# Last exponential of four attentions in two parts, and hyperbolic maps with both exponentials in one activation

**Profile.** How to read it: one execution, slowest core, us unless ns; L and a number is a source line. 1 busy time by engine, 2 the same in 40 slices (tenths; PEclk the granted TensorE clock), 3 DMA queues, 4 the chain that set the end, 5 groups by cost and what they waited for, 6 DMA issues and landing times.

```text
span 198.3 us, 4051 instructions; the slowest of 8 cores (197.0 to 198.3 us)
## 1 busy us (share of the span) xinstructions
PE 170.7 (86%) x1509; PEld 100.7 (51%) x1526; DVE 118.8 (60%) x322; ACT 125.7 (63%) x215; POOL 81.2 (41%) x194
## 2 busy tenths in 40 slices
PE   7999889879796989999889995879389989998983
PEld 2466566668565555444358553424145645443552
DVE  5698887762254798873273467414646987830341
ACT  3276788457545668778257797976447398794450
POOL 8068888139890163238910006739200332210000
PEclk9999999999999999999999999999958999999999
DMA  5852000029985200000000000039000000000001
GB/s 89 200 157 15 3 5 4 6 85 245 207 193 157 107 0 3 0 0 5 2 2 3 0 0 0 3 112 128 0 0 3 3 0 0 3 3 3 0 0 33
DMA packets 7715, 8.82 MB, mean 44 GB/s; under 512 B 3465, under 2 KB 5705, under 8 KB 7689
## 3 DMA queue, kind: packets, MB, share of 16 engines
q1 hardware_dynamic: 6473, 5.88, 12.3%
q0 software_dynamic: 992, 2.36, 5.8%
q10 hardware_dynamic: 224, 0.26, 0.7%
HBM read 7.48 MB, written 0.98 MB: 43 GB/s over the span
## 4 chain that ended last, share of the span: by engine, by line
PE 59%; DVE 26%; ACT 10%; issue 4%; DVEq 0%
PE ps L680 11%; DVE mx L1457 9%; PE ps L634 5%; PE ps L607 5%; ACT probs L1167 5%; PE ps L482 4%; PE ps L795 3%; PE ps L1015 3%; PE ps L847 2%; PE ps L622 2%; PE ps L648 2%; PE ps L719 2%; PE ps L853 2%; PE ps L863 1%; PE ps L873 1%
## 5 line engine op out<-in xcount | busy, mean ns | idle before, releaser
L1167 ACT ACTIVATE probs<-ps 128x1024 f32<-128x1024 f32 (+1 forms) x48 | 45.5, 955 | 14.3 <-PE ps L658 8.4
L1457 DVE TENSOR_REDUCE mx<-ps 128x1 f32<-128x512 f32 x64 | 40.3, 685 | 8.7 <-PE ps L607 6.7
L482 PE MATMUL ps<-mask_qk,identb 128*128 128x512 bf16 x92 | 24.9, 401 | 0.6 <-issue 0.5
L607 PE MATMUL ps<-ks_c,qc 128*128 128x512 bf16 x56 | 19.9, 386 | 2.4 <-DVE mx L1457 2.0
L399 POOL CAST nat<-mx 128x4 bf16<-128x4 f32 x16 | 3.2, 201 | 45.5 <-DVE mx L1457 45.5
L680 PE MATMUL ps<-probs,v_c 128*32 128x256 f32 x256 | 19.6, 390 | 1.1 <-ACT probs L1167 1.1
L1473 DVE RECIPROCAL rden<-ps 128x8 f32<-128x8 f32 x20 | 4.1, 205 | 26.1 <-PE ps L795 26.1
L634 PE MATMUL ps<-qc,ks_c 128*128 128x256 bf16 x128 | 19.3, 273 | 0.0
L482 PEld LDWEIGHTS ps<-mask_qk,identb 128*128 128x128 bf16 x97 | 9.8, 103 | 9.1 <-issue 2.3
L634 PEld LDWEIGHTS ps<-qc,ks_c 128*128 128x128 bf16 x128 | 11.3, 98 | 5.1 <-issue 1.6
L680 PE MATMUL ps<-probs,v_a 128*32 128x256 f32 (+1 forms) x192 | 11.1, 350 | 2.1 <-ACT probs L1167 2.0
(11 more groups left out here) (309 smaller groups left out, 380.4 us busy)
## 6 DMA issues: line engine op xcount, KB each, us to landing
chk<-ctx_all SPq DMA_DIRECT2D x1, 1344.0 KB, 16.5
ks_c<-parts_k_c POOLq DMA_DIRECT2D x8, 128.0 KB, 5.0
chk<-x_all SPq DMA_DIRECT2D x1, 1024.0 KB, 8.8
parts_k_c<-parts_ck POOLq DMA_DIRECT2D x2, 384.0 KB, 3.7
f2w<-w_f SPq DMA_DIRECT2D x1, 576.0 KB, 5.0
f1w<-w_f SPq DMA_DIRECT2D x1, 512.0 KB, 6.4
ks_c<-parts_k_c POOLq DMA_DIRECT2D x8, 64.0 KB, 6.7
rows<-bias_rows SPq DMA_DIRECT2D x1, 320.0 KB, 4.7
```

What stands on the lines that cost most here:

```text
L482: nc.tensor.matmul(bank(b), identb[:, :], mask_qk[:, :, :].rearrange("p a b -> p (a b)"), start=True, stop=True)
L607: return nc.tensor.matmul(o, pair_of(h)[base:base + n, qt * P:(qt + 1) * P], k_stack[k][base:base + n, h * SC:(h + 1) * SC], start=True, s ...
L1167: nc.scalar.activation(o[:, :, 0:n], slot[:, :, 0:n], ACT.Exp, scale=SCALE, bias=eps_col[:, 2:3] if c.kind == "hyper" else 0.0).then_inc(A ...
L1457: return nc.vector.tensor_reduce(mx[:, f:f + 1], src, AX.X, ALU.max, negate=True)
```

**Starting point.**

| what | value |
|---|---|
| time, median of 3 (lowest to highest) | 200.13 us (199.85 to 200.17) |
| profiled execution, its own time | 200.1 us |
| its span on the slowest core (8 cores) | 198.3 us (197.0 to 198.3) |
| TensorE matmul busy | 170.7 us, 86% of the span |
| ScalarE busy | 125.7 us, 63% |
| VectorE busy | 118.8 us, 60% |
| chain that ended last, by engine | TensorE 59%, VectorE 26%, ScalarE 10%, issue 4% |

**Reference program.**

```
x = x + causal_differential_attention(layernorm(x))       # a0
x = x + cross_attention(layernorm(x), ctx)                # c0
x = x + binarised_mlp_gelu(layernorm(x))                  # f1
x = x + hyperbolic_attention(layernorm(x))                # a1
x = x + cross_attention_mlp_relu(layernorm(x), ctx)       # c1
x = x + int8_swiglu(layernorm(x))                         # f2

# hyperbolic_attention: v = log_map(origin, x); q, k, vv = projections of v
#                       return project(exp_map(origin, attention(q, k, vv) @ Wo.T))
log_map: sp = clip(x[1:], -8, 8); x0 = sqrt(1 + sum(sp**2) + eps)
         xy = min(-x0, -(1 + eps)); d = max(arccosh(max(-xy, 1 + eps)), 0.001)
         direc = y + xy * x; dn = sqrt(max(inner(direc, direc), eps))
         return d * direc / (dn + eps)
exp_map: v_n = min(sqrt(max(inner(v, v), 0) + eps), 5)
         return cosh(v_n) * x + sinh(v_n) * v / (v_n + eps)
```

**Modification.**

- In every attention the last step's exponential is two activations instead of one: in a cross attention the first and the last 512 columns, in the other two the keys of the first and of the second key tile. The last group's value products wait for the first part, and from the middle key tile on for the second.
- In a cross attention the turn of the third group of four stands behind all products of the last group, and the last group is turned through bank 5 and no longer waits for the normalisation of the group before. The warm-up product ahead of the last turn stays in the hyperbolic attention alone.
- In the logarithmic map both square roots are one activation, the copy of the transposed x stands ahead of it, and an unread logarithm follows it.
- In the exponential map one activation makes the exponentials of `v_n` and of `-v_n`, where a reciprocal made the second; the polynomial for small `v_n` and the reciprocal of the denominator are worked out in another order; unread activations for the exponential and for the root stand ahead of the places where these are used.

```diff
@@ -137,9 +137,10 @@
         if c.kind == "cross":
             late = {0: 1, 1: 1.1} if g == c.groups - 2 else {}
             products += [(first + late.get(kt, kt), g, (kt,)) for kt in range(c.key_tiles)]
-            turns.append((first + c.key_tiles + {1: 2, 2: 1.5}.get(g, 0), g))
+            turns.append((first + c.key_tiles + {1: 2, 2: 3.5}.get(g, 0), g))
         else:
-            products.append((first, g, tuple(range(c.key_tiles))))
+            parts = [(kt,) for kt in range(c.key_tiles)] if g == c.groups - 1 else [tuple(range(c.key_tiles))]
+            products += [(first, g, kts) for kts in parts]
             turns.append((first + 1, g))
     return products, turns
...
@@ -368,6 +369,10 @@
             return (r * c.fills + c.before["fills"], r * c.steps + c.before["steps"], r * c.groups + c.before["groups"],
                     r * c.units + c.before["units"])
+        def exp_base(k, r):
+
+            return counts(k, r)[1] + (r if k == "a0" else ("c0", "a1", "c1").index(k))
+
         def split_max(eng, op, A, c, u, count):
             n = c.unit_cols
@@ -384,6 +389,10 @@
             last = c.kind == "cross" and g == c.groups - 1
             return bank(4 if last else 6)[:, (g % 2) * S:(g % 2 + 1) * S]
+
+        def turn_bank(c, g):
+
+            return 5 if c.kind == "cross" and g == c.groups - 1 else 7
         def pair_of(h):
             return qc[:, (h // 2) * S:(h // 2 + 1) * S]
...
@@ -768,7 +778,7 @@
                     elif what == "products":
                         kts = more[0]
                         if kts[0] == 0:
-                            pe.wait_ge(A["exp"], t0 + (i + 1) * c.spg)
+                            pe.wait_ge(A["exp"], e0 + (i + 1) * c.spg)
                             if i == 0 and k == "c0":
                                 pe.wait_ge(flag_of["gram"], 2)
                             if i == 0:
@@ -779,21 +789,23 @@
                                 pe.wait_ge(A["av_ev"], g0 + i - 1)
                             if c.kind == "cross" and i == c.groups - 1:
                                 pe.wait_ge(A["s_max"], f0 + c.fills)
+                        if i == c.groups - 1 and kts[0] == c.key_tiles // 2:
+                            pe.wait_ge(A["exp"], e0 + c.steps + 1)
                         last = value_products(k, i, kts)
                         if kts[-1] == c.key_tiles - 1:
                             last.then_inc(A["av"], 1)
                     else:
-                        if i == c.groups - 1 and k != "a0":
+                        if i == c.groups - 1 and k == "a1":
                             keep_warm(1, 2)
                         pe.wait_ge(A["av_ev"], g0 + i + 1)
                         if max_turned:
                             pe.wait_ge(A["m_ev"], max_turned)
-                        if turned:
+                        if turned and turn_bank(c, i) == 7:
                             pe.wait_ge(A["o_nrm"], turned)
                         turned += 1
                         for qt in range(TILES):
-                            last = nc.tensor.transpose(bank(7)[:, qt * P:(qt + 1) * P], av_sb[:, i % 2, qt * P:(qt + 1) * P],
-                                                       ident)
+                            last = nc.tensor.transpose(bank(turn_bank(c, i))[:, qt * P:(qt + 1) * P],
+                                                       av_sb[:, i % 2, qt * P:(qt + 1) * P], ident)
                         last.then_inc(A["o_tp"], 1)
             def tail_pe(k, r=0):
@@ -1164,8 +1176,13 @@
                         slot = ps[:, 2 * (i % 2):2 * (i % 2) + 2, :]
                         o = probs[:, i % c.ring, :].rearrange("p (a n) -> p a n", a=2)
                         n = S + P if c.kind == "causal" else 512
-                        nc.scalar.activation(o[:, :, 0:n], slot[:, :, 0:n], ACT.Exp, scale=SCALE,
-                                             bias=eps_col[:, 2:3] if c.kind == "hyper" else 0.0).then_inc(A["exp"], 1)
+                        pieces = [(o[:, :, 0:n], slot[:, :, 0:n])]
+                        if i == c.steps - 1:
+                            pieces = [(o[:, a], slot[:, a]) if c.kind == "cross" else (o[:, :, at:to], slot[:, :, at:to])
+                                      for a, (at, to) in enumerate(((0, S), (S, n)))]
+                        for to, what_in in pieces:
+                            nc.scalar.activation(to, what_in, ACT.Exp, scale=SCALE,
+                                                 bias=eps_col[:, 2:3] if c.kind == "hyper" else 0.0).then_inc(A["exp"], 1)
                         if k == "a0" and r == 0 and i in (2, 3):
                             n = (i - 2) * FH1
                             act.wait_ge(ld["weights"], 16 * 3)
@@ -1218,15 +1235,15 @@
             def hyper_in_act():
-                for i, (fn, o, s, bias) in enumerate(((ACT.Sqrt, 1, 0, eps_col[:, 1:2]), (ACT.Sqrt, 4, 3, 0.0),
-                                                      (ACT.Sqrt, 9, 8, 0.0), (ACT.Ln, 6, 5, 0.0))):
-                    if i == 0:
-                        space_norms_act(xn, 1, 1)
-                    else:
-                        act.wait_ge(hyp["v"], i + 2)
-                    nc.scalar.activation(tok[:, o, :], tok[:, s, :], fn, bias=bias).then_inc(hyp["e"], 1)
-                    if i == 2:
-                        xT_act("a1")
+                space_norms_act(xn, 1, 1)
+                nc.scalar.activation(tok[:, 1, :], tok[:, 0, :], ACT.Sqrt, bias=eps_col[:, 1:2]).then_inc(hyp["e"], 1)
+                xT_act("a1")
+                act.wait_ge(hyp["v"], 4)
+                nc.scalar.activation(tok[:, 5:7, :], tok[:, 3:5, :], ACT.Sqrt).then_inc(hyp["e"], 1)
+
+                nc.scalar.activation(unread[:, 0:1], eps_col[:, 1:2], ACT.Ln)
+                act.wait_ge(hyp["v"], 5)
+                nc.scalar.activation(tok[:, 8, :], tok[:, 7, :], ACT.Ln).then_inc(hyp["e"], 1)
             def hyper_out_act():
                 T, base = tail["a1"]
@@ -1234,13 +1251,15 @@
                 for j in range(TILES):
                     nc.scalar.activation(sq[:, j, 1:D], bank(1)[:, j * P + 1:(j + 1) * P], ACT.Square, accum_out=tok[:, 0, j:j + 1])\
                         .then_inc(hyp["e"], 1)
-                for i, (fn, o, s, bias) in enumerate(((ACT.Sqrt, 2, 1, 0.0), (ACT.Exp, 4, 3, 0.0),
-                                                      (ACT.Sqrt, 1, 0, eps_col[:, 1:2]))):
-                    if i == 2:
-                        space_norms_act(y_sb, 8, 11)
-                    else:
-                        act.wait_ge(hyp["v"], 6 + i)
-                    nc.scalar.activation(tok[:, o, :], tok[:, s, :], fn, bias=bias).then_inc(hyp["e"], 1)
+                act.wait_ge(hyp["v"], 6)
+                nc.scalar.activation(tok[:, 2, :], tok[:, 1, :], ACT.Sqrt).then_inc(hyp["e"], 1)
+
+                nc.scalar.activation(unread[:, 1:2], eps_col[:, 0:1], ACT.Exp)
+                act.wait_ge(hyp["v"], 8)
+                nc.scalar.activation(tok[:, 4:6, :], tok[:, 2:4, :], ACT.Exp).then_inc(hyp["e"], 1)
+                nc.scalar.activation(unread[:, 2:3], eps_col[:, 0:1], ACT.Sqrt)
+                space_norms_act(y_sb, 9, 10)
+                nc.scalar.activation(tok[:, 1, :], tok[:, 0, :], ACT.Sqrt, bias=eps_col[:, 1:2]).then_inc(hyp["e"], 1)
             def general_act():
                 for f in range(cfg["c0"].fills):
...
@@ -1563,19 +1588,20 @@
                 nc.vector.tensor_scalar(xn[:, :, 0], T_(1), -(1.0 + EPS), 0.0, ALU.add, ALU.min).then_inc(N["xn"], TILES)
                 link(nc.vector.tensor_scalar(T_(2), T_(1), 1.0 + EPS, None, ALU.max))
-                link(nc.vector.tensor_scalar(T_(3), T_(2), -1.0, None, ALU.add))
+                less = issued(nc.vector.tensor_scalar(T_(3), T_(2), -1.0, None, ALU.add))
+                dve.wait_ge(N["xn"], TILES * 2)
+                square = issued(nc.vector.tensor_tensor(T_(4), xn[:, :, 0], xn[:, :, 0], ALU.mult))
+                dve.wait_ge(dve_chain, less)
                 nc.vector.scalar_tensor_tensor(T_(3), T_(2), 1.0, T_(3), ALU.add, ALU.mult).then_inc(hyp["v"], 1)
-                dve.wait_ge(N["xn"], TILES * 2)
-                link(nc.vector.tensor_tensor(T_(8), xn[:, :, 0], xn[:, :, 0], ALU.mult))
-                link(nc.vector.tensor_tensor(T_(8), T_(0), T_(8), ALU.subtract))
-                nc.vector.tensor_scalar(T_(8), T_(8), EPS, None, ALU.max).then_inc(hyp["v"], 1)
+                dve.wait_ge(dve_chain, square)
+                link(nc.vector.tensor_tensor(T_(4), T_(0), T_(4), ALU.subtract))
+                nc.vector.tensor_scalar(T_(4), T_(4), EPS, None, ALU.max).then_inc(hyp["v"], 1)
                 dve.wait_ge(hyp["e"], 4)
-                nc.vector.tensor_tensor(T_(5), T_(2), T_(4), ALU.add).then_inc(hyp["v"], 1)
+                nc.vector.tensor_tensor(T_(7), T_(2), T_(5), ALU.add).then_inc(hyp["v"], 1)
+                link(nc.vector.tensor_scalar(T_(9), T_(6), EPS, None, ALU.add))
```

(70 more changed lines are left out.)

**Forecast.** Each change sits where one engine waits for one other, so savings should reach the end: 1.6 (cross) + 0.65 (hyperbolic, causal) + 0.4 (logarithmic map) + 2.3 (exponential map) + 0.7 (clock) = 5.65 us, giving 194.5 us, range 193.3 to 196.1.

**After the run.** New time over old: 0.972, so faster.

The changed kernel takes 194.45 us (median of 4, 194.3 to 194.9) where the kernel before takes 200.15 (median of 4): a ratio of 0.972, 95% interval 0.969 to 0.975. One of the four executions of the kernel before took 212.22 us, in a slower state of the chip, and the ratio leaves it out. The kernel is faster, and its time lies within 0.1 us of the predicted 194.5. The parts do not lie where they were predicted, though.

The account below looks back on a forecast made before the run.

Parts of the forecast that it names:

- The square root's table: Exponential map: the last root's 1.28 us wait for its table goes, the load running beneath VectorE's work; part of 2.3 us.
- VectorE's part of the map: Exponential map: of eight short dependent VectorE steps between exponential and large multiply three remain, some 1.2 us less.
- The clock: Behind the exponential map: with about 2 us of idling instead of 4.05, TensorE mostly keeps its clock, 0.7 us.
- The prediction's way to a slower kernel: Cross tails and their MLPs: TensorE without warm-up matmuls falls to 1.2 GHz, plus more semaphore steps: 201.0 us; slower 0.01.
- The cross attentions: End of each cross attention: halved exponential about 0.45 us, moved turn another 0.35 or so; 0.8 each, 1.6 together.
- The turn's term: Cross attentions: third group's turn moved behind the last products, under ScalarE's copy of the last group, 0.35 us or so.
- The hyperbolic attention: Last exponential of the hyperbolic attention: halving it should give 0.45 us.
- The logarithmic map and the causal attention: Logarithmic map: copy 0.55 us sooner, logarithm's factor hardly sooner, counted 0.4; causal attention: halved exponential, smaller second part, 0.2.

**Why the total came out, and which steps of the prediction missed.**

**Main cause.** The kernel went from 200.15 to 194.45 us because waits on the path that sets the end were shortened at five places, and nothing behind them took the time back. The largest is the exponential map behind the hyperbolic attention, 2.33 of the 5.57 us that the stages show (8.89 to 6.56 us); with that map alone put back as before, its stage took 8.72 us. Of it, 1.28 us is the load of the square root's table, which now runs beneath VectorE's work, and 0.99 a chain of small VectorE steps that became shorter. The two cross attentions gave 0.93 and 0.94 us, the logarithmic map 0.42, the hyperbolic attention 0.27, the causal one 0.29, and 0.34 lies ahead of any changed instruction.

**The square root's table: right.** The prediction had the load of 1.28 us vanish beneath VectorE's work. Without the unread root that asks for the table early, the map took 1.19 us longer in the median, and the part of it that holds the load took 3.37 us on every core instead of 2.09: 1.28, the whole load. The Trainium skill, "ScalarE: Activation LUTs", section "What ACT_TABLE_LOAD costs", gives 1283 ns for a load and a further drain of about 1380 ns for every switch. The load agrees with the 1.28 us of the trace; the drain does not show here, as the root started 0.01 us after the load's end (139.93 + 1.28 = 141.21, root at 141.22).

**VectorE's part of the map: about the right size, wrong reason.** The prediction counted the steps behind the exponential, eight before and three after, and took 1.2 us off. But VectorE had never waited for the exponential; from the first root to the large multiply it was working through a chain of fifteen small steps, and fourteen are left. That chain took 3.50 us before and takes 2.51 after (medians of the eight cores). Moving steps ahead of the exponential gained next to nothing: in the new order, but with a wait behind every step, the chain took 3.37 us, 0.13 less than before with one step fewer. What made the chain shorter is that steps which do not need each other are no longer waited for: with a wait behind every step the map took 7.38 us instead of 6.56, so 0.82 us lie in that alone. The load's 1.28 us and the chain's 0.99 make 2.27 of the map's 2.33; what the second exponential on ScalarE and the step fewer give by themselves was not taken apart. The Trainium skill, "VectorE: DVE Perf Modes", section "The DRAIN you can't avoid", measured eight copies that took 13.88 us with a semaphore after each or only after the last, and adds: "A next op that is not held starts earlier". For operations on two columns the trace shows the second, 0.08 us from start to start without a wait instead of 0.20 with one, so here the waits did cost time.

**The clock: missed twice.** The prediction gave 0.7 us to a TensorE that would mostly keep its clock through the shorter idle time. The idle time did fall, from 4.05 us on one core before to 1.62 on one after, but five of eight cores still show a mean granted clock of 0.991, with 0.5 (1.2 GHz) for some 3 us behind the map; three kept their clock, where before all eight fell. And the price was too high: with 16 more warm-up products in the kernel before, the granted clock stayed at 2.4 GHz on every core and the stage went from 6.66 to 6.50 us, 0.16 less, and at most 0.35 on the cores that had been low longest. The prediction took the price from two transposes, 0.69 us at the low clock instead of 0.41, and guessed the rest on top. Little else in that stretch hangs on TensorE. On a core of the changed kernel at full clock the chain that ended last goes through VectorE and ScalarE between the query projection and the next products that are needed; on a core at 1.2 GHz it goes through 2.56 us of warm-up products, and these next products start 3.68 us behind the projection's start instead of 3.58. In the changed kernel this stage gained 0.05 us.

The prediction's way to a slower kernel, a fall of the clock in both cross tails and their MLPs, did not come: in the traced execution the granted clock stayed at 2.4 GHz there on all eight cores.

**The cross attentions: right in kind, one term too small.** 0.8 us each was predicted, 0.45 from the halved exponential and 0.35 from moving the turn; 0.93 and 0.94 came. With only the turns put back as they were (place, PSUM bank and warm-up product), each lost 0.50; with only the exponential whole again, each lost 0.49. The turn's term was mis-sized: the moved turn takes itself and a pause of TensorE out from between the products, and the last turn no longer waits for the third group in bank 7 nor for a warm-up product, which the prediction named and counted at nothing.

**The hyperbolic attention: half missed.** 0.45 us was predicted, 0.27 came; with the exponential whole again it lost 0.34. The last step before, and then after, in the timelines:

```profile
131.07 1.12 ACT L1167 ACTIVATE probs<-ps,eps_col 128x1024 f32<-128x1024 f32 x1
...
132.24 1.07 PE L680 MATMUL ps<-probs,v_a 128*32 128x256 f32 x16 [0.59 <-ACT probs L1167]
```

```profile
129.19 1.26 ACT L1184 ACTIVATE probs<-ps,eps_col 128x512 f32<-128x512 f32 x2
...
129.94 1.22 PE L689 MATMUL ps<-probs,v_a 128*32 128x256 f32 x16 [0.17 <-ACT probs L1184]
...
130.51 0.16 PEld L689 LDWEIGHTS ps<-probs,v_a 128*32 128x32 f32 x8 [0.42 <-ACT probs L1184]
```

The products start 0.75 us behind the exponential's start instead of 1.17, 0.42 sooner. But two activations take 1.26 us where one took 1.12, the second half of the products waits for the second of them, and the products take 1.22 us instead of 1.07: 0.15 us goes back. In a cross attention there are twice as many products behind the exponential (32, some 1.9 us), and they run without a break: the second half is ready before it is needed.

**The logarithmic map and the causal attention.** 0.4 and 0.2 us were predicted, 0.42 and 0.29 came. In the logarithmic map ScalarE's copy came 0.55 us sooner after the block's start, and the factor from the logarithm 0.35 sooner (medians of the eight cores), though the prediction had it hardly sooner; no run takes this map apart. The causal stage varies by 0.3 us between cores, but its median is 52.06 to 52.14 us in three kernels whose last exponential is whole and 51.79 to 51.91 in five where it is in two parts, so 0.15 to 0.35 us is borne out.

The total met the forecast to 0.1 us by luck: the missing 0.65 us of the clock and 0.18 of the hyperbolic attention were mostly made up by 0.27 more in the cross attentions, 0.09 more in the causal one and 0.34 us of an earlier start that no changed instruction explains. That start is scatter: in five other kernels that hold most of the change its median was 6.04 to 6.44 us, beside 5.83 here and 6.17 before.

**What to carry to other kernels.**

Before counting the steps behind an event, see whether the waiting engine was idle ahead of it: if it was not, moving steps across the event gains nothing, and only fewer steps, or steps that need not wait for each other, shorten the chain. In a chain of tiny VectorE operations, put an independent step behind each dependent one; here four such places were worth 0.82 us. That ends where the other engine's chain becomes the longer one, as is told below. Split the last activation of a stage only as far as the consumer is busy with the first part when the second is ready, and ask for an activation table as soon as ScalarE has nothing else to do.

**What the runs showed that was not expected.**

- Two independent VectorE operations on 128 x 2 elements start 0.08 us apart, and the next that needs the first starts 0.20 us behind the first: the second one is free.
- TensorE at 1.2 GHz for 3 to 7 us cost 0.16 us in the median and 0.35 at most, as that stretch hung mostly on ScalarE and VectorE.
- After the change ScalarE is almost level with VectorE in the exponential map. On one core the chain that ended last runs through ScalarE's two table loads, at 135.70 and 137.31 us, and the squares start at 138.80, when the unread root ends. A still shorter chain on VectorE would gain little there.
- Single small VectorE steps take up to 0.52 us instead of 0.16, in the changed kernel at other places on other cores, and give the map's stage its spread (6.37 to 6.80 us after the change). What holds them was not tried.
